# Attention weights times values, two key tiles at a time, with four probability buffers

## What was changed

The products are no longer issued in every step. Odd steps t issue those of tiles t-2 and t-1 one behind the other (step 1 those of tile 0 alone), even steps none, and those of tiles 11 and 12 are issued together at the end of the pass, behind the use "M". There are four `PR` buffers, used in turn over all tiles of all batches, so the exponentials of a tile wait for the products four tiles before, also across batches.

```diff
--- before.py
+++ after.py
@@ -405,7 +405,7 @@
         V = [sb(f"V{i}", [P, KT, NH, DK + 1], F32) for i in range(2)]
         room = V[0][:, :, :, :].rearrange("p t h e -> p (t h e)")[:, 0:KT * D].rearrange("p (t d) -> p t d", d=D)
         QS = [sb(f"QS{i}", [P, NPAIR, P], F16) for i in range(2)]
-        PR = [sb(f"PR{i}", [P, NPAIR * P], F32) for i in range(3)]
+        PR = [sb(f"PR{i}", [P, NPAIR * P], F32) for i in range(4)]
         mx = sb("mx", [P, NPAIR, NG], F32)
         nmx = sb("nmx", [P, NPAIR], F32)
         mparts = sb("mparts", [P, NPAIR, 2], F16)
@@ -454,13 +454,12 @@
             return V[i][0:r, t, :, :].rearrange("p h e -> p (h e)")[:, at:at + 32]
 
         def p_buf(b, t):
-            return (t + b.par) % 3
+            return (b.n * KT + t) % 4
 
         def p_before(b, t):
 
-            if t >= 3:
-                return t - 3, 0
-            return max(s for s in range(KT) if (s + 1 - b.par) % 3 == (t + b.par) % 3), 1
+            tile = b.n * KT + t - 4
+            return divmod(tile, KT) if tile >= 0 else None
 
         with nc.Block() as block:
             @block.sync
@@ -582,10 +581,11 @@
 
                 def step(b, q, r):
                     for t in range(KT):
-                        s, before = p_before(b, t)
-                        if b.back >= before:
-
-                            act.wait_ge(pv_done, (b.n - before) * KT + s + 1)
+                        before = p_before(b, t)
+                        if before is not None:
+
+                            n, s = before
+                            act.wait_ge(pv_done, n * KT + s + 1)
                         m = rows(t)
                         for j in (2 * t, 2 * t + 1):
                             act.wait_ge(scored, b.total(2 * KT, j + 1))
@@ -892,15 +892,17 @@
                         first = (len(uses) + 1) // 2
                         for n in uses[:first]:
                             key_use(q, r, n)
-                        if t >= 1:
-                            products(b, t - 1)
+                        if t % 2:
+                            for before in range(max(t - 2, 0), t):
+                                products(b, before)
                         if t == 2 and q is None:
                             spread_totals(prev, ring[3])
                         for n in uses[first:]:
                             key_use(q, r, n)
                     if q is not None:
                         key_use(q, r, len(NUMBERED) - 1)
-                    products(b, KT - 1)
+                    for before in (KT - 2, KT - 1):
+                        products(b, before)
 
                 for i, n in enumerate(K_USES):
                     if i >= RING:
```

## The computation

```python
x = x + xattn(layernorm(x), ctx, ctx)          # x: 32 x 64 x 256, ctx: 32 x 1601 x 256
x = x + attn(layernorm(x))                     # a time-mixing and a channel-mixing block
x = x + ffn(layernorm(x))

def xattn(Q, K, V):
    q, k, v = heads(Q @ W_Q + b_Q), heads(K @ W_K + b_K), heads(V @ W_V + b_V)
    scores = einsum('bhqd,bhkd->bhqk', q, k) / sqrt(16)
    weights = softmax(scores)                  # over 1601 keys
    return combine(einsum('bhqk,bhkd->bhqd', weights, v)) @ W_O + b_O
```

## Where the time went without the edit

| | |
|---|---|
| measured, median of 3 | 1820.89 us (1815.7 to 1827.21) |
| the profiled execution | 1826.79 us, span 1825.0 us |
| PE busy | 1606.7 us (88%) |
| DVE busy | 1218.9 us (67%) |
| ACT busy | 976.5 us (54%) |
| granted clock, mean | 0.951 of 2.4 GHz |
| products (L852, matmuls) | 13312 |
| one maximum (L641 on DVE), mean | 681 ns, x768 |
| stretch 611 to 634.7 us (end of one pass) | PE 22.94, DVE 17.89, ACT 13.17 us busy |

### One profiled run, no edit

One profiled execution on the slowest core, in us unless ns is written; L12 is line 12 of the kernel. 1 busy time (PEld: TensorE's weight loads), 2 busy tenths in 40 slices (PEclk: granted clock), 3 DMA queues, 4 the chain that ended last, 5 costly groups with the idle time before them and its releaser, 6 DMA issues. The chain is left out here.

```text
span 1825.0 us, 53770 instructions
## 1 busy us (share of the span) xinstructions
PE 1606.7 (88%) x23612; PEld 1170.8 (64%) x23612; DVE 1218.9 (67%) x2221; ACT 976.5 (54%) x1721; POOL 267.6 (15%) x221
## 2 busy tenths in 40 slices
PE   4489999999999999999999999999987388888887
PEld 2256666666666676666667666666655277777776
DVE  6456666666676666666665766676674677887771
ACT  4246565665666565565666656565652244444442
POOL 0411111211111121111111211111101011111000
PEclk9799999999999999999999999999996699999999
DMA  5753344444333444433344444332332000000000
GB/s 174 164 166 97 97 110 110 116 117 124 97 97 106 105 121 105 125 112 97 97 110 117 110 114 127 96 97 61 86 90 70 0 6 6 7 1 6 6 6 12
DMA packets 82265, 158.00 MB, mean 87 GB/s; under 512 B 39504, under 2 KB 47968, under 8 KB 81264
## 3 DMA queue, kind: packets, MB, share of 16 engines
q1 hardware_dynamic: 82032, 154.57, 31.5%
HBM read 67.43 MB, written 8.39 MB: 42 GB/s over the span
## 5 line engine op out<-in xcount | busy, mean ns | idle before, releaser
L592 ACT ACTIVATE PR<-sc 128x512 f32<-128x512 f32 (+1 forms) x832 | 451.6, 597 | 161.4 <-PE sc L836 161.2
L641 DVE TENSOR_REDUCE mx<-ring 128x1 f32<-128x512 f32 x768 | 481.4, 681 | 58.5 <-PE ring L808 58.1
L526 POOL TENSOR_TENSOR cTl<-ctx_w,cTh 128x1024 f16<-128x1024 f32 x120 | 200.0, 1667 | 1006.2 <-ACT cTh L552 976.1
L852 PEld LDWEIGHTS out_ps<-PR,V 128*32 128x32 f32 x13312 | 214.7, 111 | 115.6 <-issue 76.7
L836 PE MATMUL sc<-QS,KS 128*128 128x128 f16 (+1 forms) x3328 | 259.6, 222 | 27.4 <-DVE QS L664 27.1
L852 PE MATMUL out_ps<-PR,V 128*32 128x64 f32 x13312 | 283.0, 224 | 0.1
L636 DVE SCALAR_TENSOR_TENSOR Kl<-ring,bk_c,Kh 128x512 f16<-128x512 f32 (+1 forms) x256 | 162.1, 634 | 170.7 <-ACT Kh L570 170.7
L836 PEld LDWEIGHTS sc<-QS,KS 128*128 128x128 f16 (+1 forms) x3328 | 223.4, 100 | 80.6 <-DVE QS L664 30.2
L570 ACT ACTIVATE Kh<-ring,bk_c 128x512 f16<-128x512 f32 (+1 forms) x256 | 152.1, 595 | 219.9 <-PE ring L786 219.9
L799 PE MATMUL ring<-wvh,cTh 128*128 128x256 f16 (+1 forms) x832 | 230.1, 277 | 36.0 <-DVE mx L641 34.4
L808 PE MATMUL ring<-KS,QS 96*128 96x512 f16 x768 | 257.8, 389 | 3.4 <-DVE Kl L636 0.9
(11 more groups left out here) (179 smaller groups left out, 1869.2 us busy)
## 6 DMA issues: line engine op xcount, KB each, us to landing
ctx_w<-in_ctx_T SPq DMA_DIRECT2D x32, 1601.0 KB, 7.3
KS<-Kh SPq DMA_DIRECT2D x512, 100.1 KB
KS<-Kl SPq DMA_DIRECT2D x256, 100.1 KB
QS<-q_rows SPq DMA_DIRECT2D x32, 192.0 KB, 3.2
q_rows<-qh SPq DMA_DIRECT2D x16, 256.0 KB, 4.7
xN<-in_x SPq DMA_DIRECT2D x4, 512.0 KB, 5.6
q_rows<-ql SPq DMA_DIRECT2D x8, 256.0 KB, 4.9
out_dram<-res SPq DMA_DIRECT2D x8, 256.0 KB, 2.1
```

Of the source, the lines that this page charges most:

```text
L526: pool.tensor_tensor(cTl[n % 2][:, :, w], ctxT[n % 2][:, :, w], cTh[n % 2][:, :, w], ALU.subtract).then_inc(ctx_split, 1)
L592: act.activation(PR[p_buf(b, t)][0:m, 512 * (j % 2):512 * (j % 2) + 512], sc[j % SC][0:m, :], ACT.Exp).then_inc(exped, 1)
L641: dve.tensor_reduce(mx[:, p, g:g + 1], bank[:, :], AX.X, ALU.max).then_inc(out_ring["B"], 1)
L852: last = pe.matmul(out_ps[32 * j:32 * j + 32, e, o, :], with_ones(b.par, t, h, r), PR[p_buf(b, t)][0:r, TQ * h:TQ * h + TQ], start=(t == 0 ...
```

## Expected

The prediction took TensorE's own order to bound the passes; four pairs a pass over 31 passes at 0.09 us save 11 us, 1821 - 11 = 1810 us. It predicted 1811 us, range 1796 to 1824 us.

## On the chip

The edit cost 0.89% of the run time.

| | before | after |
|---|---|---|
| median | 1824.29 us (8 runs, 1815.7 to 1827.59) | 1839.12 us (8 runs, 1835.51 to 1845.4) |
| ratio, 95% interval | | 1.0089 [1.0065, 1.0112] |
| profiled execution, span | 1825.0 us | 1836.4 us |
| PE busy | 1606.7 us | 1581.3 us |

The kernel became 14.8 us slower, 0.9%. TensorE has as many matmuls as before and is busy for 25 us less, so more than what was saved went into waiting.

The account below looks back on a forecast made before the run.

Parts of the forecast that it names:

- the four pairs that save anything: In each pass, the pairs left after two of six were discounted: 4 x 31 x 0.09 = 11 us saved.
- TensorE's own order sets the time inside the passes: In the passes TensorE issues almost without a break; no matmul is added or removed, only switching to the products can go.
- Each switch to the products costs about 0.09 us: Gap between maxima matmuls and products; six pairs a pass over 31 passes would make 17 us.
- a pair is worth up to 0.15 us: Leaving the products may cost a gap too, which would make the saving 19 us in all.
- Two of the six pairs save nothing: Tiles 1 and 2 precede the wait for the first maxima, 11 and 12 that for the QS copy; both absorb savings.
- Moving tile 11 behind the use M: At the pass end it only fills time lost anyway; the QS copy ends as late as before.
- The fourth buffer removes no wait of size: The fourth PR buffer frees ScalarE no later than before and removes no wait of size.
- the silent one between the pairs and the sum: Unstated step from four pairs saving 11 us to the sum, 1821 - 11 = 1810 us.
- The rival that was named: TensorE reaches the ring before DVE frees a bank: 0.25 us in four even steps, net 20 us, 1841 us; slower by over 1%: 0.09.
- the 0.71 for a time within 1%: Chance given to a whole-kernel time within 1% of before; faster by over 1% had 0.20, slower 0.09.

## Review

### Why the prediction was wrong

The main cause. Putting the products of two tiles together left two places in each pass of the main loop (one pass for each batch) without the products that had covered a round trip of a PSUM bank. There TensorE writes a key projection (K) into one of four banks used in turn, ScalarE reads it (0.69 us), then DVE reads it (the instruction that makes Kl, 0.75 us), and with the hand-overs TensorE gets the bank back after 1.74 us. TensorE's other work between was 1.73 us with one tile's products in it. Without them the records show it idle for 0.57 us in one place and 0.47 us in the other. By the steps' lengths this costs 1.28 us of a pass, and the four pairs that save anything give back 0.98 us, so a pass became 0.30 us longer (38.79 us before, 39.09 after, read from the passes with an even number, which hardly vary). With only the pairs kept that uncover no round trip the kernel took 1807.85 us against 1821.45 us before; with only the two that do, 1849.55 us. With the awaited DVE instruction shortened by 0.27 us both waits fell by 0.27 us and the pass by 0.53 us, and with four other DVE instructions shortened in the same way the pass stayed at 39.09 us.

Point by point:

- TensorE's own order sets the time inside the passes, and no matmul is added: the pass has the same 688 matmuls, and with pairs kept only away from the two places the pass fell by 0.49 us with no new wait. In those two places the order did not set the time.
- Each switch to the products costs about 0.09 us, and a pair is worth up to 0.15 us: too small, and no row gave the 0.15. A pair saves about 0.245 us (0.49 us of a pass for two pairs with nothing else changed). Only the gap in front of the products had been read. Most of the rest is in the group itself: 32 products take 0.58 us to the next group when alone, and 64 take 1.03 to 1.04 us, so each group has some 0.13 us that doesn't grow with its length. As an estimate from these, four pairs alone would have brought 31 x 0.98 = 30 us. The Trainium skill, "TensorE: Matmul & The Clock Gate", section "Step-by-step: what each phase is for", says that the next weights are loaded while a matmul runs when the row groups don't conflict or the load goes to the background weight buffer. The trace agrees for the scores, whose loads start 0.22 us ahead of them (653.30 and 653.52 us). The products' loads start together with the products (654.49 us both), after 0.42 us in which no weights were loaded, mostly with no releaser.
- Two of the six pairs save nothing, since a wait for DVE stands behind them: right. The value projection behind tiles 1 and 2 begins 11.90 us after the first scores of the even pass both before and after, and the scores behind tiles 11 and 12 still wait 0.83 us.
- Moving tile 11 behind the use M (the turning of the next maxima at the end of a pass) only fills lost time: right. From the start of the last key projection to the next scores it is 2.72 us before and after.
- The fourth buffer removes no wait of size: right. With four buffers and the old order the time was 1821.37 us against 1821.45 us.
- The step that failed is the silent one between the pairs and the sum: that only the two waits that show idle time had to be reckoned with. A wait without idle time was taken for one with slack. The slack could have been read before: before the change DVE ended its read of the bank (Kl) at 655.19 us, and TensorE took the bank at 655.25 us. These 0.06 us are no more than the hand-over, which takes 0.06 us after the change too, so of the 0.67 us that the products and their gap took there nothing could be removed. In the second place it was 661.97 and 662.09 us, 0.12 us with a hand-over of 0.05 us, so 0.07 us could go. Worked out from this the two places lose 0.67 and 0.60 us; they lost 0.69 and 0.59 us.
- The rival that was named, TensorE coming to the ring before DVE has freed a bank, was the right family with the wrong member. It was priced for the maxima, as a matter of DVE's load, at 0.25 us in each of four even steps. It came in two steps only, at 0.69 and 0.59 us, from the latency of a chain across two engines that were both idle before it. That its total of 1841 us lies near the measured 1839.12 us is luck: it set a loss of 31 us against a gain of 11 us, and the passes show about 40 us (31 x 1.28) against 30 us (31 x 0.98). In the same way the 0.71 for a time within 1% covers the measured 0.9%, but it was given for a gain of 11 us.

What stays open. The 0.30 us of a pass make 9.3 us of 14.8; the rest is not assigned. In the five experiments that changed the pass, too, 31 times its difference misses the whole kernel by 2 to 5 us. One thing that varies is the clock. The other passes, the odd ones, come in a short and a long kind, 1.4 to 1.7 us apart, and only the granted clock tells them apart: in each of the eight profiled executions every long one has a mean clock of 0.96 and every short one 1.00. Two odd passes before, long and short, in the windows view (the columns are from:to, length, busy time of PE, PEld, DVE, ACT and POOL, granted clock, DMA share, GB/s):

```profile
591.62:634.02 42.40, 39.28 (x688) 27.56 (x688) 27.99 (x47) 24.53 (x45) 6.87 (x4) 0.96 0.39 104
512.04:552.84 40.80, 37.68 (x688) 26.70 (x688) 27.91 (x47) 24.53 (x45) 6.87 (x4) 1.00 0.40 108
```

The profiled execution of the changed kernel had 12 long ones of 14 where that before had 9, which makes about 3 x 1.65 = 5 us. But the share of long ones also differs among kernels that have no such waits or all of them: 8 with the buffers alone, 10 with the order alone, 7 with the pairs only where a wait comes, 8 with the pairs only where none comes, 6 with the two awaited instructions shortened and 9 with four others shortened. So whether the change itself made more of them isn't settled; one execution of each can't tell. The part behind the last copy into `QS`, which the change doesn't touch, varies as well, from 472.2 to 479.4 us over the eight executions (477.9 before, 473.8 after). None of this is part of the 0.30 us, which stands in the even passes at full clock, and in the short odd ones too (40.79 us before, 41.10 after).

### What to carry to other kernels

Before work is moved out of a step, look for each buffer that is handed back through other engines across that step, and subtract the end of its last reader from the start of its next writer. What this leaves beyond the hand-over is the slack, and it, not the idle time, says how much can be taken out. Here 0.06 us lay between the two, all of it hand-over, and 0.67 us was taken out. Grouping small matmuls of one kind is still worth having, 0.245 us a pair here, if the groups are formed where no such round trip is uncovered.

### What the runs showed of the hardware that was not expected

A change of TensorE from large fp16 matmuls to 32 small fp32 products and back costs about 0.24 us in this kernel, only 0.09 us of which is a gap in front of the products. This is what joining two such groups saves.

The odd passes are 2.0 us longer than the even ones even at full clock (40.79 and 38.79 us before), and the rows put this on DVE and POOL together. DVE and POOL in an odd pass before, at the end of a softmax sum (timeline):

```profile
601.20 2.11 DVE L691 TENSOR_TENSOR o_sel<-o_sel,s_sel 128x128 f32<-128x128 f32 x1
603.34 2.29 DVE L694 TENSOR_SCALAR combT<-o_sel,bv_c 128x64 f32<-128x64 f32 x2
```
```profile
601.02 2.14 POOL L526 TENSOR_TENSOR cTl<-ctx_w,cTh 128x1024 f16<-128x1024 f32 x1 [1.62 <-ACT cTh L552]
603.43 2.15 POOL L526 TENSOR_TENSOR cTl<-ctx_w,cTh 128x1024 f16<-128x1024 f32 x1 [0.27 <-ACT cTh L552]
```

The DVE rows end 0.15 and 0.05 us behind POOL's. In the even pass the two small DVE instructions of L694 took 0.42 us together. They began 0.22 us ahead of POOL's second instruction there, and 0.09 us ahead of it above:

```profile
645.60 0.42 DVE L694 TENSOR_SCALAR combT<-o_sel,bv_c 128x64 f32<-128x64 f32 x2
```
```profile
645.82 2.05 POOL L526 TENSOR_TENSOR cTl<-ctx_w,cTh 128x1024 f16<-128x1024 f32 x1 [0.41 <-ACT cTh L552]
```

In all eight traces L694 ends 12.0 us after the copy into `QS` in every even pass and 14.0 us after it in every odd one, short or long. No run moved one of the two instructions, so that POOL holds DVE is read from these times and not tested.

The Trainium skill, "VectorE: DVE Perf Modes", section "Two Vector instructions with no wait between them", speaks of a second SBUF read interface of DVE that is shared with GpSimd and that an instruction with two SBUF tensor inputs uses. The trace agrees for L691, which has two such inputs and took 1.98 to 2.11 us for 128 elements, ending about 0.15 us behind a POOL instruction in the odd and the even pass; for L694, with one tensor input, no run here shows by which way it is held.

The delay goes on to TensorE, which then waits 2.29 us for the first maxima in the odd pass (0.28 us in the even one). In the long pass above the granted clock fell behind this wait: from 606.5 to 611 us the profile gives 0.62 as the mean, between the two levels of 2.4 and 1.2 GHz, where the stretches before and after have 1.00. That is 0.38 x 4.5 = 1.7 us of clock lost, about what a long pass has over a short one. The short odd pass at 512 us had the same wait of 2.29 us and kept the full clock, so the wait alone doesn't decide it, and what does is not shown.
